# An expert layer whose gathered rows are split into fp16 parts before they are turned, and turned by DMA transposes

## What was changed

ScalarE and VectorE split the gathered rows as they lie, row by row, into `xp` (per row: 256 high, 256 low values), reading SBUF. SyncE, whose program in this stage held only the final copy, gets a loop: when both parts of a tile are there, it issues two DMA transposes, one for each 128 rows, from `xp` to `xt`. TensorE's transposes and their PSUM tile are gone; its first hidden group waits for the DMAs' semaphore, and the matmuls read `xt`.

```diff
-        xhi = [sb(f"xhi{i}", [P, KD, MT], F16) for i in range(2)]
-        xlo = [sb(f"xlo{i}", [P, KD, MT], F16) for i in range(2)]
+        xp = [sb(f"xp{i}", [P, SUB, 2, D], F16) for i in range(2)]
+        xt = [sb(f"xt{i}", [P, 2, KD, MT], F16) for i in range(2)]
...
-        p_x = ps("p_x", [P, KD, MT], F32)
...
             def _(sp):
+                def turn(j, u):
+
+                    sp.wait_ge(xlo_done, j + 1)
+                    sp.sem_inc(x_turn, 1)
+                    wait(sp, h_ps, G * (j - 1))
+                    sp.sem_inc(x_turn, 1)
+                    for s in range(SUB):
+                        sp.dma_start_transpose(xt[u][:, :, :, s * P:(s + 1) * P].rearrange("p a k n -> p (a k) n"), xp[u][:, s, :, :].rearrange("p a d -> p (a d)")).then_inc(xt_here[u], 16)
+
+                steps(sp, turn)
                 copy(sp, 0)
...
-                    wait(pool, x_ps, j - 1)
+                    wait(pool, xlo_done, j - 1)
...
-                def turn(j, u):
-                    pe.wait_ge(x_here[u], 16 * SUB * ((j - u) // 2 + 1))
-                    wait(pe, xhi_done, j)
-                    wait(pe, xlo_done, j)
-                    for s in range(SUB):
-                        for k in range(KD):
-                            last = pe.transpose(p_x[:, k, s * P:(s + 1) * P], xs[u][:, s, k * P:(k + 1) * P], cst["ident"][:, :])
-                    last.then_inc(x_ps, 1)
...
                     if g == 0:
-                        pe.wait_ge(xlo_done, j + 1)
+                        pe.wait_ge(xt_here[u], 16 * SUB * ((j - u) // 2 + 1))
...
-                                last = pe.matmul(p_1[g][:, f, :], w, xp[u][:, k, :], start=(n == 0), stop=(n == 3 * KD - 1))
+                                last = pe.matmul(p_1[g][:, f, :], w, xt[u][:, xpart, k, :], start=(n == 0), stop=(n == 3 * KD - 1))
...
-                        if g == 1 and has(j + 1):
-                            turn(j + 1, 1 - u)
...
                 def high(j, u):
-                    act.wait_ge(x_ps, j + 1)
-                    wait(act, h_ps, G * (j - 1))
-                    act.activation(xhi[u][:, :, :], p_x[:, :, :], ACT.Copy).then_inc(xhi_done, 1)
+                    act.wait_ge(x_here[u], 16 * SUB * ((j - u) // 2 + 1))
+                    wait(act, xt_here[u], 16 * SUB * ((j - u) // 2))
+                    act.activation(xp[u][:, :, 0, :], xs[u][:, :, 0:D], ACT.Copy).then_inc(xhi_done, 1)
...
-                    dve.tensor_tensor(xlo[u][:, :, :], p_x[:, :, :], xhi[u][:, :, :], ALU.subtract).then_inc(xlo_done, 1)
+                    dve.tensor_tensor(xp[u][:, :, 1, :], xs[u][:, :, 0:D], xp[u][:, :, 0, :], ALU.subtract).then_inc(xlo_done, 1)
```

More of the change, by code:

```diff
@@ L1532, in expert_block @@
         x_here, y_saved = [sem(f"x_here{i}") for i in range(XB)], [sem(f"y_saved{i}") for i in range(2)]
-        x_ps, xhi_done, xlo_done, h_ps, relu_done, hhi_done, hlo_done, y_ps, y_done = (
-            sem("x_ps"), sem("xhi_done"), sem("xlo_done"), sem("h_ps"), sem("relu_done"), sem("hhi_done"), sem("hlo_done"), sem("y_ps"), sem("y_done"))
+        xt_here, x_turn = [sem(f"xt_here{i}") for i in range(2)], sem("x_turn")
+        xhi_done, xlo_done, h_ps, relu_done, hhi_done, hlo_done, y_ps, y_done = (
+            sem("xhi_done"), sem("xlo_done"), sem("h_ps"), sem("relu_done"), sem("hhi_done"), sem("hlo_done"), sem("y_ps"), sem("y_done"))
         G = FB // 2
@@ L1630, in hidden @@
                         n = 0
-                        for part, xp in ((0, xhi), (0, xlo), (1, xhi)):
+                        for part, xpart in ((0, 0), (0, 1), (1, 0)):
                             for k in range(KD):
                                 w = cst["w1"][:, bass.ds(e, 1), k, part, c0:c0 + P].rearrange("p a f -> p (a f)")
-                                last = pe.matmul(p_1[g][:, f, :], w, xp[u][:, k, :], start=(n == 0), stop=(n == 3 * KD - 1))
+                                last = pe.matmul(p_1[g][:, f, :], w, xt[u][:, xpart, k, :], start=(n == 0), stop=(n == 3 * KD - 1))
                                 n += 1
@@ L1650, in output @@
                         last.then_inc(y_ps, 1)
-                turn(0, 0)
                 def body(j, u):
```

## What the kernel has to compute

```python
D, E, F, TOPK = 256, 8, 1024, 2
logits = xf @ router_w + router_b                 # xf: 4096 x 256
topk_w, topk_i = top_k(softmax(logits), TOPK)     # normalised, spread into gates[token, expert]
h = relu(einsum('th,ehf->tef', xf, w1) + b1)      # per chosen expert: 256 -> 1024
y = einsum('tef,efh->teh', h, w2) + b2            # 1024 -> 256
x = x + gb * einsum('te,teh->th', gates, y)
```

## Baseline

| | |
|---|---|
| time before, median of 3 (lowest to highest) | 1456.95 us (1454.23 to 1458.88) |
| the profiled execution: its own time / its span | 1456.11 us / 1454.3 us |
| granted TensorE clock, mean over the span | 0.837 |
| TensorE busy, share of the span | 1115.6 us, 77% |
| VectorE / ScalarE / GpSimd busy | 948.7 / 644.8 / 643.3 us |
| DMA, hardware queue of SyncE / software queue of GpSimd, share of 16 engines | 17.1% / 10.2% |

### One profiled run, no edit

One profiled execution on the slowest core, in us unless ns is written; L12 is line 12 of the kernel. 1 busy time (PEld: TensorE's weight loads), 2 busy tenths in 40 slices (PEclk: granted clock), 3 DMA queues, 4 the chain that ended last, 5 costly groups with the idle time before them and its releaser, 6 DMA issues. The chain is left out here.

```text
span 1454.3 us, 29323 instructions
## 1 busy us (share of the span) xinstructions
PE 1115.6 (77%) x7670; PEld 666.0 (46%) x7671; DVE 948.7 (65%) x2307; ACT 644.8 (44%) x1389; POOL 643.3 (44%) x664
## 2 busy tenths in 40 slices
PE   7993002888778788888899478239999999999992
PEld 4441001232222222222233256217888888888882
DVE  5765888765555555555566388676777777777772
ACT  3773623454544554544457344104443444444440
POOL 1787722344343333333322489312454445544441
PEclk9996555587987877777779798559999999999996
DMA  5345822011111111111010399101233222332235
GB/s 195 131 152 169 265 71 47 17 27 28 28 27 26 26 35 24 29 26 26 16 35 4 113 271 283 37 11 34 45 48 49 47 43 44 49 50 45 43 41 134
DMA packets 84387, 101.55 MB, mean 70 GB/s; under 512 B 17008, under 2 KB 71984, under 8 KB 84208
## 3 DMA queue, kind: packets, MB, share of 16 engines
q1 hardware_dynamic: 61200, 74.70, 17.1%
q0 software_dynamic: 21632, 23.11, 10.2%
q10 hardware_dynamic: 1504, 3.15, 0.7%
HBM read 62.26 MB, written 42.84 MB: 72 GB/s over the span
## 5 line engine op out<-in xcount | busy, mean ns | idle before, releaser
L891 DVE TENSOR_REDUCE attend_mxh<-attend_p_a 128x1 f32<-128x512 f32 x416 | 274.5, 688 | 214.8 <-PE attend_p_a L1022 157.6
L961 ACT ACTIVATE w<-attend_p_b 128x409 f32<-128x409 f32 x480 | 232.2, 514 | 218.5 <-PE attend_p_b L1038 177.2
L1683 ACT ACTIVATE expert_hr<-expert_p,b1t 128x256 f32<-128x256 f32 x312 | 131.1, 471 | 225.2 <-PE expert_p L1634 197.1
L1595 POOL DMA_INDIRECT acc_d<-expert_ys,expert_drop x78 | 127.1, 1630 | 211.2 <-DVE expert_ys L1716 183.1
L1648 PE MATMUL expert_p<-w,expert_hhi 128*128 x1248 | 213.7, 273 | 7.7 <-DVE expert_hlo L1741 7.5
L1634 PE MATMUL expert_p<-expert_xhi,w 128*128 128x256 f16 x1248 | 214.1, 274 | 3.6 <-DVE expert_xlo L1724 1.5
L1038 PE MATMUL attend_p_b<-attend_qt,w 98*128 98x409 bf16 x480 | 189.7, 399 | 16.1 <-ACT w L961 10.8
L1022 PE MATMUL attend_p_a<-w,attend_qt 96*128 96x512 bf16 x384 | 178.4, 468 | 5.8 <-DVE attend_mxh L891 3.8
L846 POOL DMA_INDIRECT attn_d<-attend_outs,idx x96 | 93.8, 978 | 175.9 <-DVE attend_otail L915 156.4
L1648 PE MATMUL expert_p<-w,expert_hlo 128*128 x624 | 170.1, 273 | 0.0
L1048 PE MATMUL attend_p_o<-w,attend_vh 128*32 128x409 f32 x1024 | 138.9, 620 | 8.2 <-ACT w L961 7.6
(11 more groups left out here) (296 smaller groups left out, 1751.9 us busy)
## 6 DMA issues: line engine op xcount, KB each, us to landing
q_d<-project_q SPq DMA_DIRECT2D x32, 256.0 KB, 2.3
w<-in_L_ffn_w SPq DMA_DIRECT2D x16, 512.0 KB, 4.3
route_wraw<-in_L_ffn_w SPq DMA_DIRECT2D x16, 512.0 KB, 5.1
k_d<-project_k SPq DMA_DIRECT2D x48, 128.0 KB
w<-k_d SPq DMA_DIRECT2D x32, 192.0 KB
x<-in_L_attn_x SPq DMA_DIRECT2D x8, 512.0 KB
attn_d<-zero SPq DMA_DIRECT2D x8, 512.0 KB, 5.8
w<-k_d SPq DMA_DIRECT2D x32, 128.0 KB
```

Of the source, the lines that this page charges most:

```text
L891: dve.tensor_reduce(mxh[:, c, k:k + 1], chunk_bank(a)[:, :], AX, ALU.max).then_inc(a_done, 1)
L961: act.activation(prob[:, j, :], tile_bank(j)[:, 0:TOP], ACT.Exp, scale=SCALE).then_inc(prob_done, 1)
L1595: pool.indirect_dma_start(out=io["acc_d"], out_offset=bass.IndirectOffsetOnAxis(ap=drop[u][:, s:s + 1], axis=0), in_=ys[u][:, s, :], in_of ...
L1683: act.activation(hr[g % 2][:, f, :], p_1[g][:, f, :], ACT.Relu, bias=cst["b1t"][:, bass.ds(e * FB + 2 * g + f, 1)], scale=1.0 / WSCALE).th ...
```

## Forecast, written ahead of the run

TensorE, busy 98 of every 100 us, was taken as the bound. 1.2 us of stall less 0.44 and 0.28 us, net 0.48 us x 38 = 18 us, plus 4 us in the first tile: 1457 + 22 = 1479 us, range 1440 to 1550.

## On the chip

Slower: a run takes 2.9% more time than it did.

| | before | after |
|---|---|---|
| time, median of 10 runs | 1453.9 us (1444.2 to 1458.9) | 1495.05 us (1483.9 to 1501.6) |
| ratio, with its 95% interval | | 1.0289 (1.0253 to 1.0326) |
| profiled execution, span | 1454.3 us | 1491.6 us |
| expert stage, from its first gather to the end of its last matmul | 451.9 us (976.54 to 1428.48) | 494.2 us (971.04 to 1465.19) |

The change makes the kernel 2.9% slower, 41 us, and the expert stage of the profiled execution is 42.2 us longer. (The stages ahead of it happened to end 5.5 us earlier in that execution, so the spans differ by less.)

The account below looks back on a forecast made before the run.

Parts of the forecast that it names:

- TensorE sets the pace, and its four transposes a tile are worth 17 us: Expert stage: TensorE is busy 98 of every 100 us; removing its transposes, 0.44 us a tile, gains at most 17 us.
- 3.4 us of work are left when the split is done: Each tile: from the split's low part at 1169.14 to the end of TensorE's matmuls at 1172.56, 3.4 us.
- The pair takes 4.6 us, twice a plain transfer of 256 KB: Two DMA transposes of the next tile: estimated at 4.6 us, twice the 2.3 us of a plain transfer.
- The stall, 1.2 us a tile: Before a tile's first matmul: TensorE stands 1.2 us, as the pair takes 4.6 us against 3.4 us left.
- The stall hides a wait of 0.28 us a tile for VectorE, worth 10.6 us: After a tile's first group: TensorE's wait of some 0.28 us for VectorE would be hidden by the stall.
- The first tile shows 4 us openly: First tile: its 4 us for the pair are not covered by other work and add to the time.
- its worst case: Transposes of a tile queue behind gathers and cost 6.5 us, giving 1550 us; slower in general had chance 0.58.
- The clock stays as it was: TensorE where the change acts: granted clock noted as 1.00; no change of it and no size was forecast.

## Afterwards

### Why the prediction was right in its direction and short by half in its size

The main cause: the pair of DMA transposes lands later than TensorE runs out of work, and it does so in every tile. TensorE's stalls for it are 54.6 us over 38 tiles; what TensorE saves by not turning, 17 us, does not make up for them. With some of the longer stalls the granted clock also fell to half for a while, worth some 10 us. With the split (ScalarE's high and VectorE's low part) moved one group of matmuls earlier and nothing else changed, the stalls behind the first tile fell to 4.1 us and the kernel took 1458.8 us instead of 1495. The forecast was 1479 us, 22 us slower; 41 us were measured, inside its range of 1440 to 1550. Of the some 20 us that the forecast missed, about 10 are the clock, 9 are longer stalls (54.6 us against 1.2 us in each of 38 tiles, 45.6 us), and 4 are a wait that was credited too high; some 3 us go the other way.

- **TensorE sets the pace, and its four transposes a tile are worth 17 us.** Held. With no gathers and an earlier split, so that little waited, the expert stage was 9.9 us shorter than before: the 17 us, less some 3 us in the first tile and 4 us of stalls in three of the next five.
- **3.4 us of work are left when the split is done.** Nearly: 3.78 us in nearly every tile. Most of the difference is the end of TensorE's work, which was taken as 1173.0; the last matmul before the change ends at 1173.27.
- **The pair takes 4.6 us, twice a plain transfer of 256 KB.** This was a guess, as no row showed a transpose by DMA, and it was too small: 5.15 us on the mean, 4.10 to 7.27 us. And it was one figure where there are two. Without gathers the pair takes 4.1 us in most tiles, 0.36 us too long. With them the mean is 1 us higher. The prediction kept contention for its worst case; it is the ordinary one: without gathers the kernel took 1456.5 us instead of 1495.
- **The stall, 1.2 us a tile.** 1.37 us in the 37 tiles from the third on: the longer pair, less the longer remainder of work. The second tile's 4.1 us bring the mean to 1.44 us; there TensorE has less work, as the first tile has no output matmuls beside it.
- **The stall hides a wait of 0.28 us a tile for VectorE, worth 10.6 us.** Too large: 6.4 us. The wait was read from one tile; the waits of TensorE list it 19 times, 7.5 us in all. That sum was there to be read.
- **The first tile shows 4 us openly.** Held: 3.8 us.
- **The clock stays as it was.** Not said, but taken for granted, and wrong by about 10 us, the largest single miss: with five of the long stalls the granted clock fell from 1.00 to 0.50, four times for 3.4 us and once, in the second tile, for 6.8 us. With the split one group earlier it was 1.00 from 1000 to 1400 us; only a fall of 3.4 us behind the second tile's stall was left.

What the DMA engines do with the pair is a small part of its latency. Between 1030 and 1420 us of the changed kernel, 64 transposes moved 8.29 MB over SyncE's queue (q1; q0 is GpSimd's; packets, MB, share of 16 engines):

```profile
q0 software_dynamic: 12292, 16.86, 30.1%
q1 hardware_dynamic: 34403, 8.29, 10.4%
...
expert_xt<-expert_xp SPq DMA_TRANSPOSE x64
```

10.4% of 390 us over 32 pairs is 1.27 us of all 16 engines a pair, about 206 GB/s; yet the fastest pair needs 4.1 us from the low part to the matmul. The Trainium skill, "DMA: Bandwidth & Descriptors", section "Latency and other measured facts", gives a DMA transpose 261 GB/s where a middle dimension is not contiguous, and some 350 to 400 GB/s where it is; by that the pair's data would be an estimated 0.7 to 1.0 us. That agrees roughly with the engines' 1.27 us in this trace, and differs from the 4.1 us that a consumer waits. The same page of the Trainium skill, section "Issuing engines are not separate DMA queues", says that DMAs of SyncE and GpSimd end up on the same 16 engines and interleave. The runs fit that: SyncE's pair took 5.15 us on the mean beside GpSimd's gathers, and 4.1 us in most tiles without them.

What stays open: with the split one group earlier the kernel should have taken about 1441 us and took 1458.8. Of that, 4.1 us are the stalls that are left, and 8.4 us are longer waits for VectorE (15.9 us instead of 7.5), behind a ReLU, that of the last group of hidden-layer matmuls, that begins up to 1 us late in most tiles because TensorE's signal for it is late. The earlier place alone is not the cause: the kernel before, with TensorE's transposes and the split at that place, took the same time as before (ratio 0.9999). Without the gathers the wait was 5.7 us, no ReLU was late, and the time was 1445.2 us. How the gathers, with or without transposes, delay the signal was not shown.

### What to carry to other kernels

Work that is moved from the busiest engine to a DMA is free only if its whole latency (issue, transfer, landing, and what else is in flight) fits into the work that the consumer has left; measure that remainder in the timeline before choosing where the stage goes. Here a pair of 128 KB transposes needed 4.1 us alone and 5.15 us beside the gathers, against 3.78 us, and one group of matmuls of earlier start took nearly all of the stalls away, though the kernel was then no faster than before the change (ratio 1.0026). A wait that a forecast credits to every tile is read from the sum of the waits, not from one tile.

### What the runs showed of the hardware that was not expected

- The granted clock fell mostly behind a stall: with four stalls of 2.0 to 3.5 us it was 1.00 while TensorE stood, and 0.50 for some 3.4 us from 0.5 to 1.4 us after TensorE was busy again. With the one stall of 4.1 us it fell 3.2 us into the stall. Five more stalls of 2.0 to 2.5 us had no fall behind them.
- Two DMA transposes from one queue cost about 1.25 us of issue each, one after the other: in the second tile one took 2.66 us from the split to the matmul, and the pair 3.98 us.
- Beside gathers, TensorE's signal for the last of four groups of hidden-layer matmuls came late, and with it ScalarE's ReLU: by 0.3 to 0.5 us in 16 of 39 tiles of the kernel before, and by up to 1 us in most tiles with DMA transposes and the split one group earlier. In the two kernels without gathers it was late in no tile. The signals of the other three groups were on time nearly always.
